# A chain of four per-sample layers: base weight and scaled sign mask merged into one fp32 matrix per batch, multiplied as two column tiles

## The diff under test

q is no longer split. Each mask tile becomes signs, and the signs times the batch's coefficient plus the tile of q become the matrix of that batch, in fp32 and in place. VectorE merges 13 of the 16 tiles of a pair (one operation per batch), GpSimd three (6, 10, 14); GpSimd also makes the signs of the even tiles, ScalarE of the odd ones. x3 is kept once, transposed, in fp32. The back of a pair is then 16 tiles times two fp32 products: 128 features by 64 tokens of one batch against 512 columns, the two batches writing the lower and the upper 64 rows of one PSUM bank. They stand in four groups of four tiles within the iteration. Coefficient and sign are already in the product, so that the end is one addition of the bias per half. Nearly all moves of x3 into its transposed place go to ScalarE. The ring holds all 16 mask tiles of a pair.

```diff
+    ON_POOL = (6, 10, 14)
+    ON_DVE = [s for s in range(STEPS) if s not in ON_POOL]
...
+            def merge(q, s):            # VectorE
...
+                for b in range(2):
+                    ins = nc.vector.scalar_tensor_tensor(
+                        out=slot(s, False)[:, b, :], in0=slot(s, False)[:, b, :],
+                        scalar=coeff_sb[:, bass.ds(2 * q + b, 1)],
+                        in1=q_raw[:, k, HALF * h:HALF * h + HALF], op0=ALU.mult, op1=ALU.add)
+                ins.then_inc(w_dve, 1)
...
+            def to_sign(q, s):          # GpSimd
+
+                pool.wait_ge(mask_ok[s], 16 * (q + 1)).then_inc(mask_seen, 1)
+                nc.gpsimd.tensor_scalar(slot(s, False), slot(s), 2.0, -1.0, ALU.mult, ALU.add).then_inc(sign_even, 1)
+
+            def to_scaled(q, s):
...
+                for b in range(2):
+                    ins = nc.gpsimd.tensor_scalar(slot(s, False)[:, b, :], slot(s)[:, b, :], coeff_now[:, b, 0:1],
+                                                  coeff_now[:, b, 1:2], ALU.mult, ALU.add)
...
+            def merge(q, s):
...
+                nc.gpsimd.tensor_tensor(slot(s, False), slot(s, False), q_part, ALU.add).then_inc(w_pool, 1)
+
+            def weights(q, more):
...
+                to_sign(q, 4)
...
+                to_scaled(q, 6)
+                to_sign(q, 8)
+                merge(q, 6)
+                to_scaled(q, 10)
+                to_sign(q, 12)
+                merge(q, 10)
+                to_scaled(q, 14)
+                merge(q, 14)
+                if more:
+                    to_sign(q + 1, 0)
+                    to_sign(q + 1, 2)
...
-            def finish_base(q, h, banks, out_sb, last=False):
+            def finish(q, h):
...
+                nc.vector.tensor_tensor(out_sb[:, :], back_ps[h][:, :], bias_sb[:, HALF * h:HALF * h + HALF], ALU.add)\
+                    .then_inc(out_ok, 1)
...
-                for n, (a, b) in enumerate(((1, q_hi), (1, q_lo), (4, q_hi))):
-                    ins = mm(ps, x3t_of(k, end, slice(a, a + 2)), b[:, k, cols],
-                             start=(k == 0 and n == 0), stop=(k == KT - 1 and n == 2))
...
-                for b, ps in enumerate(banks[1:]):
-                    ins = mm(ps[:, :], x3t_of(k, end, slice(2 * b, 2 * b + 2)), signs[:, b, :],
-                             start=(k == 0), stop=(k == KT - 1))
...
+            def product(ps, s, cols):
+
+                k = s % KT
+                for b in range(2):
+                    ins = mm(ps[TOK * b:TOK * b + TOK, cols], x3t[:, k, b, :], slot(s, False)[:, b, cols],
+                             start=(k == 0), stop=(k == KT - 1))
                 return ins
...
+            def back_group(q, n):
...
+                for s in range(4 * n, 4 * n + 4):
+                    weights_ready(q, s)
+                    product(back_ps[h], s, slice(0, HALF)).then_inc(slice_used, 1)
...
+            front = [("back", 0)] + [("v", k) for k in range(KT)] + [("x3", 0, k) for k in range(3)] + [("low",)]
+            front += [("x3", 0, 3), ("x3", 0, 4), ("x3", 0, 5), ("lora",), ("x3", 0, 6), ("x3", 0, 7), ("x3", 1, 0)]
+            front += [("back", 1), ("x3", 1, 1), ("gated",), ("x3", 1, 2), ("x3", 1, 3), ("tail", 0), ("back", 2)]
+            front += [("x3", 1, 4), ("x3", 1, 5), ("x3", 1, 6), ("x3", 1, 7), ("tail", 1), ("back", 3)]
```

More of the change, by code:

```diff
@@ L101, in layers_kernel @@
     place[0] = o_m2_lo
-    q_hi, _ = at("q_hi", [P, KT, D], F32R)
-    x3t, o = at("x3t", [P, KT, 6, TOK], F32R)
-    x3_raw, _ = at("x3_raw", [P, KT, 6, TOK], F32, o)
+    w_right, _ = at("w_right", [P, KT, 2, HALF], F32)
+    mask_right, _ = at("mask_right", [P, KT, 2, HALF], I32, o_m2_lo)
+    x3t, _ = at("x3t", [P, KT, 2, TOK], F32)
+    place[0] = o_m2_lo + 4 * KT * NEXT
     m2_hi, _ = at("m2_hi", [P, KT, NEXT], F32R, o_m2)
@@ L114, in layers_kernel @@
     x_in, o = at("x_in", [P, D], F32)
-    last_out = [at(f"last_out{h}", [P, HALF], F32, o + 4 * HALF * h)[0] for h in range(2)]
+    last_out, _ = at("last_out", [P, HALF], F32, o)
     yt, o_yt = at("yt", [P, KT, 2, P], F32R)
     bw_raw, _ = at("bw_raw", [P, KT, RL], F32, o_yt)
[L118 to L121, removed]
+    out_sb, _ = at("out_sb", [P, HALF], F32)
+    a_raw, _ = at("a_raw", [P, 2, KT, RL], F32)
     bias_sb, _ = at("bias_sb", [P, D], F32)
-    sign, o_ring = at("sign", [P, RING, 2, HALF], F32R)
-    mask_in, _ = at("mask_in", [P, RING, 2, HALF], I32, o_ring)
+    w_left, o_ring = at("w_left", [P, KT, 2, HALF], F32)
+    mask_left, _ = at("mask_left", [P, KT, 2, HALF], I32, o_ring)
     m0_hi, m0_lo, m0_raw = [], [], []
@@ L136, in layers_kernel @@
     lang_f, _ = at("lang_f", [P, PAIRS], F32)
-    coeff_sb, _ = at("coeff_sb", [P, PAIRS], F32)
+    coeff_sb, _ = at("coeff_sb", [P, NB], F32)
+    coeff_two, _ = at("coeff_two", [P, NB, 2], F32)
+    coeff_now, _ = at("coeff_now", [P, 2, 2], F32)
     lang_hot, _ = at("lang_hot", [P, PAIRS, E], BF16)
@@ L163, in layers_kernel @@
         c_ps = [bank("c0"), bank("c1")]
[L164 to L169, removed]
+        back_ps = [bank("d0"), bank("d1")]
+        last_ps = [back_ps[1], c_ps[1]]
+        set_ps = [[c_ps[0], c_ps[1], back_ps[0]], [r0, r1, r2]]
         ident_ok = sem("ident_ok")
@@ L204, in layers_kernel @@
         moved_act, moved_dve = sem("moved_act"), sem("moved_dve")
[L205 to L212, removed]
+        mask_ok = [sem(f"mask_ok{s}") for s in range(STEPS)]
+        mask_seen, coeff_ok = sem("mask_seen"), sem("coeff_ok")
+        sign_even, sign_odd = sem("sign_even"), sem("sign_odd")
+        w_dve, w_pool, slice_used = sem("w_dve"), sem("w_pool"), sem("slice_used")
+        bias_in, out_ok, stored = sem("bias_in"), sem("out_ok"), sem("stored")
         x_v = x.rearrange("(n b) c f -> n (b c) f", b=2)
@@ L229, in y_cols, with quadrant, slot @@
             return slice(TOK * b, TOK * b + TOK)
[L231 to L242, removed]
+        def quadrant(h, i, j):
             src = x3b[BLK * i:BLK * i + BLK, :].rearrange("p (k j c) -> p k j c", k=KT // 2, j=4)[:, :, j, :]
             at_c = BLK * (i % 2)
-            return half_of(h, end, True)[BLK * j:BLK * j + BLK, :, 3 * (i // 2), at_c:at_c + BLK], src
+            return x3t[BLK * j:BLK * j + BLK, 4 * h:4 * h + 4, i // 2, at_c:at_c + BLK], src
+        def slot(s, whole=True):
+            left, right = (mask_left, mask_right) if whole else (w_left, w_right)
+            return left[:, s, :, :] if s < KT else right[:, s - KT, :, :]
         def in8(ps):
@@ L342, in iteration @@
                 q = t - 1
-                for s in range(STEPS):
[L344 to L355, removed]
+                if prefetch:
+                    sp.wait_ge(y_done, 2 * t + 2)
+                    load_g(t + 1)
+                    load_x(t + 1)
+                    sp.wait_ge(a_lo_ok, t + 1)
+                    load_a(labelers_of(t + 1))
+                for s in range(STEPS):
                     sp.wait_ge(slice_used, STEPS * q + s + 1)
-                    load_mask(q if s < STEPS - RING else q + 1, (s + RING) % STEPS)
+                    load_mask(q + 1, s)
                     if s == 9:
-                        sp.wait_ge(out_ok, 2 * q + 2)
+                        sp.wait_ge(out_ok, 2 * q + 3)
                         store(q, 0)
-                if prefetch:
-                    sp.wait_ge(out_ok, 2 * q + 3)
-                    store(q, 1)
+                sp.wait_ge(out_ok, 2 * q + 4)
+                store(q, 1)
             with sp.Fori(1, PAIRS - 1) as t:
@@ L367, in _ @@
             iteration(PAIRS - 1, False)
[L368 to L373, removed]
+            q = PAIRS - 1
+            sp.wait_ge(out_ok, 2 * q + 3)
+            store(q, 0)
             quarter = HALF // 2
             for c in range(2):
-                sp.wait_ge(out_ok, 2 * PAIRS + 1 + c)
+                sp.wait_ge(out_ok, 2 * q + 4 + c)
                 cols = slice(quarter * c, quarter * c + quarter)
-                sp.dma_start(out_v[PAIRS - 1, 1][:, cols], last_out[1][:, cols]).then_inc(stored, 16)
-            sp.wait_ge(stored, 16 * (2 * PAIRS + 1))
+                sp.dma_start(out_v[q, 1][:, cols], last_out[:, cols]).then_inc(stored, 16)
+            sp.wait_ge(stored, 16 * (2 * PAIRS + 2))
         @block.gpsimd
@@ L405, in _ @@
                 pool_diag(q_raw[:, k, P * k:P * k + P]).then_inc(q_diag, 1)
+            pool.wait_ge(q_diag, KT)
+            pool.wait_ge(tables_ok, 1 + 2 * E + 2)
+            with pool.Fori(0, PAIRS - 1) as q:
+                weights(q, True)
+            weights(PAIRS - 1, False)
         @block.scalar
@@ L471, in y_hi @@
                 hi(yt[:, :, 0, y_cols(b)], in8(ps)).then_inc(y_hi_ok, 1)
-            def q_upper(k):
-                act.wait_ge(q_diag, k + 1)
-                hi(q_hi[:, k, :], q_raw[:, k, :]).then_inc(q_hi_ok, 1)
             def to_sign(q, s):
[L479 to L484, removed]
+                act.wait_ge(mask_ok[s], 16 * (q + 1))
```

(251 more changed lines are left out.)

196 lines of the change are left out of this document (37 added, 159 removed), and 4 rows, old and new, of the table fill.

## The computation

```
x  = x + L0(x)        # shared W plus a low-rank delta picked per batch
x  = x + L1(x)        # a 64x64 matrix picked per batch
x3 = x + L2(x)        # shared W plus the top 2 of 8 low-rank experts, gated per token
base = einsum('bsi,oi->bso', x3, W) + b
sign = 2 * mask - 1                            # mask: int32 [32, 1024, 1024], zeros and ones
diff = einsum('bsi,bio->bso', x3, sign)
out  = x3 + base + diff * coeff[:, None, None]
```

## Where the time went without the edit

| | |
|---|---|
| median of 3 runs | 698.42 us (697.82 to 698.66) |
| profiled execution: time, span | 697.38 us, 695.5 us |
| TensorE matmul busy | 685.0 us (98%), 4342 instructions |
| VectorE busy | 455.2 us (65%) |
| ScalarE busy | 306.7 us (44%) |
| GpSimd busy | 15.1 us (2%) |
| granted TensorE clock | full in all 40 slices |
| DMA | 170.26 MB, 245 GB/s over the span; 71.9% of the engines' time |
| chain that ended last | TensorE 92%, DMA 3%, VectorE 2% |
| from the first y product of a pair to that of the next | 34.9 us (113.4 to 636.6 us for 15 steps) |

### Its profile

One profiled execution on the slowest core, in us unless ns is written; L12 is line 12 of the kernel. 1 busy time (PEld: TensorE's weight loads), 2 busy tenths in 40 slices (PEclk: granted clock), 3 DMA queues, 4 the chain that ended last, 5 costly groups with the idle time before them and its releaser, 6 DMA issues.

```text
span 695.5 us, 13228 instructions
## 1 busy us (share of the span) xinstructions
PE 685.0 (98%) x4342; PEld 593.2 (85%) x4342; DVE 455.2 (65%) x1072; ACT 306.7 (44%) x574; POOL 15.1 (2%) x25
## 2 busy tenths in 40 slices
PE   8999999999999999999999999999999999999997
PEld 7999999788888888888888888888888888888876
DVE  5721225776767776768686768686768676777657
ACT  5411214544445454535353535353636363545353
POOL 4100001000000000000000000000000000000000
PEclk9999999999999999999999999999999999999999
DMA  8410155677878787878787878787878787778893
GB/s 333 129 48 30 61 152 193 219 247 264 263 268 280 266 283 249 286 263 282 256 294 247 296 239 304 242 307 227 311 248 298 258 289 265 278 267 288 278 359 123
DMA packets 89520, 170.26 MB, mean 245 GB/s; under 512 B 9762, under 2 KB 14754, under 8 KB 89506
## 3 DMA queue, kind: packets, MB, share of 16 engines
q1 hardware_dynamic: 89218, 169.68, 71.9%
q10 hardware_dynamic: 288, 0.40, 0.3%
HBM read 161.66 MB, written 8.39 MB: 244 GB/s over the span
## 4 chain that ended last, share of the span: by engine, by line
PE 92%; DMA 3%; DVE 2%; ACT 1%; SPq 1%; issue 1%; DVEq 0%; POOL 0%; ACTq 0%; POOLq 0%
PE d_base L974 24%; PE c L947 22%; PE d_m L981 15%; PE r L867 7%; PE r L924 6%; PE c L867 5%; PE c L963 3%; PE d_base L867 3%; PE r L911 2%; DMA mask_in<-in_mask 1%; PE c L961 1%; PE c L974 1%; DMA a_raw<-in_labelers 1%; DMA m_raw<-in_w 1%; PE r L981 1%
## 5 line engine op out<-in xcount | busy, mean ns | idle before, releaser
L947 PE MATMUL c<-pv_hi,yt 128*128 128x448 f32 (+1 forms) x512 | 183.7, 387 | 0.0
L974 PE MATMUL d_base<-q_hi,x3t 128*128 128x512 f32 (+1 forms) x488 | 176.4, 393 | 0.1
L480 ACT ACTIVATE sign<-mask_in 128x1024 fp32r<-128x1024 int32 x124 | 129.1, 1054 | 72.4 <-DMA mask_in<-in_mask 71.9
L981 PE MATMUL d_m<-sign,x3t 128*128 128x512 f32 x480 | 141.9, 392 | 0.0
L499 ACT ACTIVATE x_raw<-x3b 32x128 f32<-32x128 f32 x248 | 76.1, 307 | 87.8 <-DVE x3b L672 45.4
L947 PEld LDWEIGHTS c<-pv_hi,yt 128*128 128x128 f32 x512 | 96.3, 188 | 19.2
L974 PEld LDWEIGHTS d_base<-q_hi,x3t 128*128 128x128 f32 x488 | 91.4, 188 | 19.3 <-issue 0.2
L981 PEld LDWEIGHTS d_m<-sign,x3t 128*128 128x128 f32 x480 | 90.0, 188 | 18.5 <-DVE out_sb L754 0.4
L643 DVE TENSOR_SCALAR sign<-mask_in 128x1024 fp32r<-128x1024 int32 x124 | 84.2, 691 | 28.7 <-DMA mask_in<-in_mask 26.7
L947 PE MATMUL c<-pv_lo,yt 128*128 128x512 f32 (+1 forms) x256 | 97.4, 380 | 0.0
L974 PE MATMUL d_base<-q_lo,x3t 128*128 128x512 f32 (+1 forms) x244 | 95.7, 392 | 0.0
(11 more groups left out here) (143 smaller groups left out, 790.7 us busy)
## 6 DMA issues: line engine op xcount, KB each, us to landing
mask_in<-in_mask SPq DMA_DIRECT2D x248, 512.0 KB, 5.8
x_in<-in_x SPq DMA_DIRECT2D x16, 512.0 KB, 4.3
out_x<-out_sb SPq DMA_DIRECT2D x30, 256.0 KB, 4.1
q_raw<-in_w3t SPq DMA_DIRECT2D x8, 512.0 KB, 5.4
last_mask<-in_mask SPq DMA_DIRECT2D x8, 512.0 KB, 8.4
m_raw<-in_m2ext SPq DMA_DIRECT2D x7, 580.0 KB, 9.0
a_raw<-in_labelers SPq DMA_DIRECT2D x30, 128.0 KB, 2.7
m_raw<-in_w SPq DMA_DIRECT2D x6, 512.0 KB, 3.4
```

What stands on the lines that cost most here:

```text
L480: nc.scalar.activation(sign[:, s % RING, :, :], mask_in[:, s % RING, :, :], ACT.Copy, scale=2.0, bias=-1.0).then_inc(sign_odd, 1)
L947: ins = mm(c_ps[h][:, 0:n_cols], yt[:, k, a, :], b[:, k, cols], start=(k == 0 and n == 0), stop=False)
L974: ins = mm(ps, x3t_of(k, end, slice(a, a + 2)), b[:, k, cols], start=(k == 0 and n == 0), stop=(k == KT - 1 and n == 2))
L981: ins = mm(ps[:, :], x3t_of(k, end, slice(2 * b, 2 * b + 2)), signs[:, b, :], start=(k == 0), stop=(k == KT - 1))
```

## Timing with the edit

The kernel now needs 7.1% more time.

The changed kernel takes 746.12 us (median of 4 runs, 744.43 to 752.24), the kernel before on the same chip 698.12 us: 1.0705 times as long (95% interval 1.0644 to 1.0767). It was forecast at 668 us.

What follows compares the result with a forecast made beforehand. TensorE was taken as the bound: 31.8 us per pair plus about 1.2 for contention, 33.0 instead of 34.9, saving 15 x 1.9 = 28 us and about 2 at the end; 668 us, 8 in 10 between 642 and 722.

Steps and rivals of the forecast that it cites:

- what TensorE gains: Back of a pair: 32 fp32 products take 15.5 us instead of 18.6, so TensorE needs 31.8 us per pair, saving 3.1.
- the price of a merge: VectorE in the loop: 26 merges at about 0.75 us, 19.5 us, with some 9 us that stay 28.4 us per pair.
- the term for the contention: GpSimd's operations beside VectorE's merges in the loop: both stretch, giving back about 1.2 us per pair, so 33.0 us.
- 2 us had been forecast as saved: End of the kernel: about 2 us saved, because the last pair has fewer products.
- The forecast's case for a slower kernel: Loop: GpSimd, slowed threefold beside merges, needs some 37 us per pair and becomes the bound, 729 us; slower had 0.30.

## Review

### Why the prediction was wrong

**The main cause.** The kernel was forecast to gain 30 us and lost 48. The change puts operations of GpSimd beside merges of VectorE that read two SBUF tensors, and the two hold each other up, each until the other's operation ends. A merge takes 0.74 us with nothing of GpSimd beside it, 1.10 on average in this kernel and up to 2.88. With the merges' second tensor taken from PSUM, all else as it was, the kernel took 659.2 us instead of 746.1; with GpSimd's operations cut to 8 columns, 658.8; with GpSimd's share given to ScalarE and VectorE and no work left out, with VectorE's list in a better order, 676.1. That better order alone, with GpSimd's share where it was, took 719.3. The kernel before took 698.1.

What the trace shows of the mechanism: a merge that started 0.49 us into a 2.79 us addition of GpSimd took 2.85 us and ended 0.55 us after that addition. All 162 merges over 0.9 us end 0.53 to 0.56 us after an operation of GpSimd. The Trainium skill, SBUF — State Buffer, section "Who interferes with whom", says that a VectorE instruction with two SBUF inputs contends with a GpSimd instruction that reads SBUF, and that one with at most one SBUF input, outside VectorE's 2-port modes, does not. The Trainium skill, SBUF — State Buffer, section "SBUF: two separate sides", calls the ports that the two engines share an exclusive lock, held for the whole instruction. The runs agree with both: a long merge ends when GpSimd's operation lets it, a fixed 0.55 us later, and with one SBUF input no merge passed 0.753 us.

**Right: what TensorE gains.** It was forecast that 32 fp32 products on two halves of the array take 15.5 us (14.8 to 17.6) instead of 18.6 for 80 products. They take 4 x 3.65 = 14.6 us. With the merges cut to 8 columns, so that TensorE alone is the bound, a pair takes 31.7 us by the same count, and 31.8 was said. That the two agree so closely is in part luck: the back came out 0.9 us shorter, and the rest of the pair, which was to stay, longer: in the steps with a back 32.2 - 14.6 = 17.6 us, 35.6 - 18.6 = 17.0 before.

**Right: the price of a merge.** 0.75 us was taken from the multiply-add of before, and 0.74 is what it costs alone. 26 of them do fit beside TensorE: with the second tensor from PSUM, and so without the hold, a pair takes 32.5 us, and VectorE is busy 25.5 us of a pair with a back (28.4 was said).

**Wrong: the term for the contention.** The forecast let GpSimd's operations and VectorE's merges run side by side, stretching each other a little: "I expect this to stretch both and to give back about 1.2 us per pair", with VectorE at 28.4 us of work per pair and so under TensorE's 31.8. It gives back 37.5 - 32.5 = 5.0 us per pair, 15 x 5.0 = 75 us. Most of the rest of the 87 us lies after the last y product (65.2 us against 54.8 with the second tensor from PSUM), where TensorE waits up to 3.8 us for a merge; there 2 us had been forecast as saved, and 6 more than before were spent. The merges cost (437.7 - 285.5) / 16 = 9.5 us more of VectorE's time per pair, and VectorE was busy 273.6 of 300 us, which is 35.0 us of a 38.4 us pair. The 1.2 us was a guess between two known ends. The runs give numbers for a bound: without the hold VectorE needed 25.5 us per pair (230.2 of 300 us, of a pair of 33.2), and GpSimd's operations 17.1 (274 us for its six groups in the same run, by 16). If all of GpSimd's work held VectorE up, VectorE would need 42.6 us. What was measured, 35.0, lies between the 25.5 and this sum.

**Wrong: which engine pays.** The forecast's case for a slower kernel, 729 us, named GpSimd as the bound, slowed threefold to 37 us per pair. GpSimd's operations took 367 us instead of 274, 1.3 times as long, some 23 us per pair; it idled for masks in 92 of 300 us of the loop, and with the merges cut it kept TensorE's pace. VectorE is the one without slack, with a list whose front operations (lowering y, picking the low rank) stand behind merges. So holds became waits of TensorE, 2.98 us before the low-rank transpose in one pair, and after it the granted clock was 0.51 in a stretch of 7 us. The forecast had no term for these waits nor for the clock. Against the run with the merges cut, a step with a back takes 38.5 us instead of 32.2. Of these 6.3 us about 4.2 are idle time of TensorE (33.7 of 300 us, against 0.8); the rest is by estimate mostly its lower clock (a mean granted clock of 0.95 in these 300 us, which is worth 1.9 us of 38.4). Moving the front operations forward alone brought 746.1 to 719.3 us: a second, smaller cause. It seems to matter only through the first, since with the old order and no hold the kernel took 659 us; the new order without the hold and with GpSimd's share in place was not run.

**Why the rows had not said it.** The rows of GpSimd before the change showed 0.46 us for a short addition alone and 1.58 beside VectorE's subtractions, and were read as GpSimd's loss. VectorE's side of it stood in the same trace (ns min/median/max):

```profile
L556 DVE TENSOR_TENSOR q_lo<-q_raw,q_hi x8: 1217/1226/1525, 116.7 to 139.7; 128x1024 fp32r<-128x1024 f32 x8
```

Such a subtraction took 1.22 us alone and 1.53 where it started just after one of GpSimd's additions of 0.46 us. GpSimd's operations were short there, so VectorE lost little; with operations of 1 to 2.8 us on GpSimd it loses much more.

### What to carry to other kernels

Elementwise work on GpSimd is not free room beside VectorE: where VectorE's operations read two SBUF tensors, take the sum of both engines' times as the upper end of what VectorE needs (here 25.5 + 17.1 = 42.6 us per pair, and 35.0 measured) instead of the larger of the two, and see which of the two the bounding engine waits for. Before giving work to GpSimd, ask whether one operand of VectorE can come from PSUM, or whether ScalarE has room; here ScalarE, busy 47% of the time, had it. In an engine's list, operations that release the bounding engine stand ahead of those with slack, all the more when their neighbours' lengths vary.

### What the runs showed of the hardware

- Two fp32 products of 128 rows by 64 columns that write the two halves of a bank run together: their instructions start in pairs 0.006 us apart, one pair every 0.43 us. 16 instructions of 512 columns take 3.65 us, 0.228 us each, as fast as fp32r products over the whole array (0.23 us), with twice as many instructions per product. What such a product takes alone was not measured.
- A merge costs the same with two SBUF tensors (0.743 us) as with one in PSUM and one in SBUF (0.741 us).
- Over 1024 columns GpSimd needs about 1.05 to 1.1 us for int32 signs and 2.37 to 2.40 us for a two-tensor addition when VectorE's merges do not hold it.
- In the changed kernel 14 of the 16 idle gaps of TensorE between 2.9 and 4.1 us went with a stretch at its lower clock: a granted clock of 0.51 on average over 7 us around the end of one of them, where 512-column products followed each other in 0.43 us instead of 0.23. With GpSimd cut to 8 columns no gap in the loop was longer than 1.14 us, and the mean granted clock was 1.000.
